# A prologue reordered: the queries' weight split between the context's pieces on GpSimd, the last norm factors later, the output weight's low half in two later pieces

## The chip, the cores and the metric

The kernel runs on one core of a Trainium2 chip. The time is the device time of one execution, in microseconds (us); of several runs the median is given. Engines are named as in the profile: PE (TensorE), DVE (VectorE), ACT (ScalarE), POOL (GpSimd), SP (the queue that issues most transfers).

## The reference

One layer of a gated cross-attention block with a mixture of experts, in float32, for 8 batches of 256 tokens of width 256 and a context of 120 rows per batch:

```python
x = x + tanh(g_xattn) * xattn(layernorm(x), ctx)     # 16 heads of 64
x = x + tanh(g_ffn) * moe(layernorm(x))              # 8 experts, width 1024, the best 2 per token
# xattn: q = x @ w_q; k, v = split(ctx @ w_kv)
#        softmax(q k^T / 8) v, then @ w_out + b_out
# moe:   logits = x @ Wr^T; gates of the two best of softmax(logits), scaled to sum 1
#        out = sum over the two of gate * (silu(x @ W1[e]^T) @ W2[e]^T)
```

## The kernel before, in words

Products are made in float16 with two halves: each operand is scaled by a power of two, its high half is the rounded value, its low half what the rounding left, and a product is three matmuls (high*high, high*low, low*high; helper `three`, L1660). So every weight has to be split before its first use in this form: ACT writes the high half (`weight_high`, L793), and VectorE (`weight_low`, L1185) or POOL (`weight_low`, L659) the low half. POOL works in WEIGHT_PARTS = 4 column pieces of two instructions each, L671 (scale in place) and L672 (subtract the high half); VectorE does a piece in one instruction, L1190. PIECES (L107) names the pieces: weight 0 is the context, 1 the keys' weight, 2 the queries', 3 the values', 4 the output's. The first batch's query, key and value products run in float32 straight from the raw weights (`plain`), since the split isn't ready; that is why POOL's `weight_low` also waits for those products before it scales the raw weight in place.

Each engine has a list of steps, written out by hand, in a loop over p; a step's argument says which batch it works on, and it does nothing outside its range. The order of a list is the order on that engine. Around the change:

- POOL (L722 to L769): in the first pass `norm_factors(b, 1)`, the context's low half and the second half of the queries' low half (columns 512 to 1023). In the next pass the low chunks of the first expert's two weights (`split_low`, L647, instructions L653 and L655 or L657), between them the softmax's low parts for units 0 and 1 of the first batch (`p_low`, L603, instruction L608, one for each of two heads' halves), then `norm_factors(b, 2)` (L546 to L565, eight short instructions, the second a power), which gives the layer norm's scale and shift for batches 3 to 7. Then the low parts of units 2 and 3, and the same again for the second expert and the second batch.
- ACT (L1006 to L1080): `exps` (L850) makes a unit's exponentials twice, in float32 and as the high half; it waits until POOL has made the low part of the unit before (`pT_low`). `norm_x` (L876) normalises a batch; for batch 3 and later it needs the third set of norm factors. `weight_sum` (L900) and `weight_diagonals` prepare the bound of an expert's weights.
- VectorE (L1527 to L1644): copies of low halves out of PE's banks (L1202, L1204), `norm_o` (L1380, instructions L1387 and L1390), which divides an attention output by its sum and so frees PE's one output bank, `row_max` (L1367), `split_low` (L1356), and `weight_low(p, 4, 0)`, the output weight's low half in one instruction, ahead of `norm_o(p, 1, 0)`.
- PE (L1967 to L2052): `q_product` of batch 1 waits for the low half of its half of the queries' weight, `k_product` and `v_product` of batch 1 for the whole context's (L1703, L1727, L1740). `values(b, u, t)` (L1884) waits for the low part of unit u and for the `norm_o` of the value product before it, as all share one bank. `out_product` (L1791) waits for the output weight's low half. `filler` makes matmuls that nobody reads.

After the attention's batches the tokens, sorted by expert, go through 39 expert tiles; their weights come back from device memory in 1 MB transfers. The change touches nothing there.

Of the kernel before, what the change touches and what calls it, by code (L numbers as in the profile page):

```python
# [17 lines left out]
B, N, D = 8, 256, 256  # L18
M = 120
HEADS, DH = 16, 64  # L20
INNER = HEADS * DH
# [67 lines left out]
WEIGHT_PARTS = 4  # L89
# [15 lines left out]


PIECES = (((M, B * M),), ((0, INNER // 2), (INNER // 2, INNER)), ((0, INNER // 2), (INNER // 2, INNER)),  # L107
          ((0, INNER // 2), (INNER // 2, INNER)), ((0, D),))


class Jobs:
# [62 lines left out]
def build(nc, x, ctxT, wq, wkv, wo, bo, gx, gf, w1, w2, wr, out, xn2_dram, table, w1_dram):  # L174
    ctx = ExitStack()
    with ctx:
# [356 lines left out]
        def _(pool):  # L533
# [122 lines left out]
                else:  # L656
                    pool.tensor_tensor(w2_part(q, 1, c), chunk, w2_part(q, 0, c), ALU.subtract).then_inc(w2_low[k], 1)  # L657

            def weight_low(b, i, j):  # L659
                if b:  # L660
                    return
                lo, hi = PIECES[i][j]
                raw = RAWS[i][:, :, lo:hi]
                pool.wait_ge(w_high[i][j], 1)

                for name in {1: ("K" + "ab"[j],), 2: (f"Q{2 * j}", f"Q{2 * j + 1}"), 3: ("V" + "ab"[j],)}.get(i, ()):
                    pool.wait_ge(job_full, JOBS.fulled(name, 0))
                n = (hi - lo) // WEIGHT_PARTS
                for c in range(0, hi - lo, n):
                    part = raw[:, :, c:c + n]  # L670
                    chain.link(pool.tensor_scalar(part, part, up[:, i:i + 1], None, ALU.mult))  # L671
                    ins = pool.tensor_tensor(half(i, 1, lo + c, lo + c + n), part, half(i, 0, lo + c, lo + c + n), ALU.subtract)  # L672
                    if c + n < hi - lo:
                        chain.link(ins)
                ins.then_inc(w_low[i][j], 1)

            def find_rows(b, late):
                if b != (EARLY_B, B)[late] - 1:
# [43 lines left out]
            for p in range(-8, B + 3):  # L722
                p_low(p + 6, 2, 1)
                scatter(p + 4, 1)
                norm2_factors(p + 5)
                p_low(p + 6, 3, 0)
                tile_add(p + 4, 2)
                p_low(p + 6, 3, 1)
                split_low(p + 7, 0, 1)
                tile_gather(p + 6, 2)  # L730
                tile_gather(p, 12)
                split_low(p + 7, 0, 3)
                norm_factors(p + 8, 0)
                p_low(p + 7, 0, 0)
                tile_add(p + 1, 4)
                find_rows(p + 1, 1)
                tile_gather(p + 6, 3)
                tile_add(p + 4, 3)
                tile_add(p + 1, 5)
                p_low(p + 7, 0, 1)  # L740
                tile_gather(p + 4, 9)
                find_rows(p + 4, 0)
                tile_add(p + 5, 0)
                constants(p + 8)
                split_low(p + 7, 1, 2)
                tile_add(p, 7)
                split_low(p + 7, 1, 3)
                p_low(p + 7, 1, 0)
                tile_gather(p + 6, 4)
                p_low(p + 7, 1, 1)  # L750
                tile_add(p + 1, 6)
                tile_add(p - 3, 8)
                norm_factors(p + 8, 1)
                tile_gather(p + 5, 6)
                tile_gather(p + 5, 7)
                tile_gather(p + 7, 0)
                tile_gather(p + 4, 10)
                weight_low(p + 8, 0, 0)
                residual(p + 6, 1)
                tile_gather(p + 6, 5)  # L760
                tile_add(p + 5, 1)
                residual(p + 6, 0)
                norm_factors(p + 7, 2)
                weight_low(p + 8, 2, 1)
                tile_gather(p + 7, 1)
                p_low(p + 7, 2, 0)
                tile_gather(p + 5, 8)
                scatter(p + 5, 0)
                tile_gather(p + 2, 11)  # L769
# [7 lines left out]
        def _(act):  # L777
# [220 lines left out]
            def tile_high(b, t):  # L998
                if b == B - 1:
                    xs_part(t, t % 2)  # L1000
# [5 lines left out]
            for p in range(-2, B + 21):  # L1006
                tile_hidden(p - 1, 0, 0)
                norm2(p - 2)
                tile_hidden(p - 14, 8, 0)
                split_high(p, 1, 1)  # L1010
                weight_high(p + 1, 1, 0)
                tile_hidden(p - 2, 2, 1)
                q_high(p + 1, 3)
                weight_max(p + 1, 3)
                tile_hidden(p - 1, 0, 1)
                exps(p, 0, 0)
                q_high(p + 1, 1)
                exps(p, 0, 1)
                split_high(p, 1, 0)
                k_high(p + 1, 0)  # L1020
                v_high(p, 1)
                weight_high(p, 3, 1)
                o_high(p - 1, 0, 0)
                exps(p, 1, 0)
                o_high(p - 1, 1, 1)
                norm_x(p + 2)
                exps(p, 1, 1)
                tile_hidden(p - 21, 9, 1)
                weight_high(p + 1, 1, 1)
                tile_high(p - 8, 6)  # L1030
                weight_high(p + 1, 2, 0)
                o_high(p - 1, 0, 1)
                tile_high(p - 2, 4)
                tile_hidden(p - 8, 4, 1)
                k_high(p + 1, 1)
                gate_ratio(p - 2)
                tile_high(p - 21, 10)
                weight_high(p, 4, 0)
                tile_high(p - 1, 2)
                tile_hidden(p - 13, 7, 1)  # L1040
                tanh_gates(p - 1)
                q_high(p + 1, 2)
                exps(p, 2, 0)
                exps(p, 2, 1)
                weight_sum(p + 1, 0)
                x_high(p + 2)
                tile_hidden(p - 8, 5, 0)
                tile_hidden(p - 3, 3, 0)
                weight_sum(p + 1, 1)
                weight_diagonals(p + 1)  # L1050
                exps(p, 3, 0)
                tile_hidden(p - 1, 1, 0)
                weight_high(p + 1, 3, 0)
                tile_hidden(p - 1, 1, 1)
                weight_max(p + 2, 1)
                tile_high(p, 0)
                tile_hidden(p - 10, 6, 1)
                exps(p, 3, 1)
                tile_high(p - 13, 9)
                tile_hidden(p - 10, 7, 0)  # L1060
                weight_high(p + 2, 0, 0)
                weight_high(p + 2, 2, 1)
                split_high(p + 1, 0, 0)
                tile_high(p, 1)
                tile_high(p - 1, 3)
                tile_hidden(p - 19, 8, 1)
                load_silu(p)
                o_high(p, 1, 0)
                v_high(p + 1, 0)
                tile_hidden(p - 20, 9, 0)  # L1070
                tile_hidden(p - 1, 2, 0)
                split_high(p + 1, 0, 1)
                tile_hidden(p - 6, 3, 1)
                tile_high(p - 5, 5)
                q_high(p + 2, 0)
                tile_hidden(p - 8, 5, 1)
                tile_high(p - 9, 8)
                tile_high(p - 8, 7)
                tile_hidden(p - 8, 6, 0)
                tile_hidden(p - 7, 4, 0)  # L1080
# [10 lines left out]
        def _(dve):  # L1091
# [431 lines left out]
            def tile_gated(b, t):  # L1523
                if b == B - 1:
                    y_gated(t, t % XG)

            for p in range(-3, B + 25):  # L1527
# [6 lines left out]
                slots(p - 2)  # L1534
                out_scale(p - 1)
                tile_scales(p, 0, 1)
                weight_low(p, 4, 0)
                tile_low(p - 3, 5)
                route(p - 2)
                tile_h_low(p - 24, 9, 0)  # L1540
# [26 lines left out]
                count_tiles(p - 2, 0, 1)  # L1567
                first_context(p + 2, 0)
                max_rows(p + 1, 0)
                x_stats(p + 2, 1)  # L1570
                weight_max(p + 3, 0)
                weight_scales(p + 1)
# [7 lines left out]
                row_max(p + 1, 2)  # L1580
                tile_low(p, 1)
                norm_o(p, 2, 1)
                tile_gated(p - 3, 2)
                split_low(p + 1, 0, 0)
                o_low(p, 1, 0)
# [71 lines left out]
        def _(pe):  # L1657
# [133 lines left out]
            def out_product(b, t, i):  # L1791
                if not 0 <= b < B:
                    return
                name = f"PJ{t}"
                dst = bank_free(name, b) if i == 0 else j_bank[JOBS.bank(name, b)]
                if b == 0:
                    pe.wait_ge(w_low[4][0], 1)
                pe.wait_ge(job_free, JOBS.freed(f"OT{t}" + "ab"[i], b))
                for ic in range(4 * i, 4 * i + 4):
                    for a, c in ((0, 0), (0, 1), (1, 0)):  # L1800
                        ins = pe.matmul(dst[:, 0:D], oT[t][:, a, ic, :], wos[:, c, ic, :], start=(ic + a + c == 0),  # L1801
                                        stop=(ic == IC - 1 and a == 1))
                if i:
                    ins.then_inc(job_full, 1)
# [308 lines left out]
```

## Time and profile before

| | us |
|---|---|
| median of 3 runs | 549.62 |
| lowest, highest run | 547.28, 551.62 |
| the profiled execution | 552.6 |
| its span, first to last instruction | 550.9 |
| PE busy in the span | 495.7 (90%) |
| POOL, ACT, DVE busy | 367.3, 370.7, 364.0 |

The rows further down come from the one profiled execution; their times count from the first instruction of its span. A busy time of PE counts matmuls that are pipelined, so it is no measure of how fast they run.

### The profile page before, as it was taken

The page shows a single profiled execution, that of the slowest core. Times are in us where ns is not written, and L with a number is a line of the kernel's source. Part 1 is how long each engine was busy: PE and PEld are TensorE (multiplying, and loading weights), DVE is VectorE, ACT ScalarE, POOL GpSimd, SP SyncE. Part 2 cuts the span into 40 slices and gives each one's busy share as a digit, 9 for nine tenths or more (in the row PEclk, how much of TensorE's full clock was granted, in tenths as well). Part 3 has the DMA queues.
Part 4 walks back from the last instruction along what each step waited for, and adds up shares of the span by engine and source line. Part 5 has one row for each costly group of instructions (what it writes and reads, how often), then busy time and mean ns, then how long its engine had stood idle before and what let it go on. Part 6 is the DMA issues. An engine that isn't in the chain of part 4 may idle for free.

```text
span 550.9 us, 17909 instructions
## 1 busy us (share of the span) xinstructions
PE 495.7 (90%) x6630; PEld 439.1 (80%) x6631; DVE 364.0 (66%) x858; ACT 370.7 (67%) x576; POOL 367.3 (67%) x385
## 2 busy tenths in 40 slices
PE   2888799999999999999496998999999999999994
PEld 2876688887888978787376886898898988989893
DVE  4797899898889989898995554553434444344441
ACT  1786999998989989889646365455454554555541
POOL 5399979798989899898978265523535445354343
PEclk9998889999999999999978799999999999999998
DMA  7952406172442516153257245876876867678622
GB/s 280 396 172 78 174 12 223 47 249 63 168 144 93 199 43 231 42 187 104 90 188 248 91 148 186 259 215 186 255 219 204 261 206 258 211 209 258 202 39 29
DMA packets 35042, 94.57 MB, mean 172 GB/s; under 512 B 4508, under 2 KB 24476, under 8 KB 27646
## 3 DMA queue, kind: packets, MB, share of 16 engines
q1 hardware_dynamic: 25812, 82.79, 43.1%
q0 software_dynamic: 8592, 10.81, 9.8%
q8 instruction: 40, 0.66, 0.5%
q10 hardware_dynamic: 576, 0.14, 0.1%
q14 instruction: 22, 0.17, 0.1%
HBM read 74.45 MB, written 19.28 MB: 170 GB/s over the span
## 4 chain that ended last, share of the span: by engine, by line
PE 63%; DVE 10%; ACT 8%; issue 7%; POOL 6%; DMA 2%; another core or an unknown queue 2%; POOLq 0%; ACTq 0%; SPq 0%; DVEq 0%
PE o_bank L1665 21%; PE st_bank L1665 19%; PE j_bank L1665 8%; PE j_bank L1801 3%; PE st_bank L1878 2%; PE j_bank L1761 2%; ACT w2s L906 2%; PE max_pair L1857 2%; ACT pT L863 2%; POOL w2s L671 2%; PE max_pair L1919 2%; DMA w2s<-in_wq 1%; PE j_bank L1825 1%; POOL stage L653 1%
## 5 line engine op out<-in xcount | busy, mean ns | idle before, releaser
L711 POOL DMA_INDIRECT out<-yt,row_of x39 | 63.8, 1637 | 111.8 <-DMA out<-yt,row_of 88.3
L1503 DVE SCALAR_TENSOR_TENSOR hT<-hf,h_scale,hT 128x512 f16<-128x512 f32 x78 | 58.5, 752 | 94.1 <-ACT hT L995 92.4
L1665 PE MATMUL st_bank<-xsT,w_tile 128*128 128x128 f16 x1872 | 115.4, 222 | 1.2 <-issue 1.0
L1665 PE MATMUL o_bank<-w2s,hT 128*128 x936 | 110.5, 274 | 4.2 <-issue 3.1
L1665 PEld LDWEIGHTS st_bank<-xsT,w_tile 128*128 128x128 f16 x1872 | 110.6, 100 | 3.8 <-issue 2.5
L1665 PEld LDWEIGHTS o_bank<-w2s,hT 128*128 128x128 f16 x936 | 89.7, 98 | 16.7 <-issue 6.4
L989 ACT ACTIVATE hf<-st_bank,z_scale 128x512 f32<-128x512 f32 x78 | 52.9, 679 | 46.9 <-PE st_bank L1665 37.8
L608 POOL TENSOR_TENSOR pT<-pT 120x512 f16<-120x512 f32 x64 | 77.0, 1214 | 7.3 <-ACT pT L863 7.0
L995 ACT ACTIVATE hT<-hf,h_scale 128x512 f16<-128x512 f32 x78 | 56.3, 722 | 12.4 <-ACT hf L989 4.5
L862 ACT ACTIVATE pT<-st_bank,exp_bias,logit_scale 120x512 f32<-120x512 f32 x64 | 50.2, 784 | 19.6 <-PE st_bank L1881 11.8
L653 POOL TENSOR_SCALAR stage<-stage,upw 128x512 f32<-128x512 f32 x32 | 56.7, 1773 | 0.1
L863 ACT ACTIVATE pT<-st_bank,exp_bias,logit_scale 120x512 f16<-120x512 f32 x64 | 50.3, 785 | 0.0
L700 POOL DMA_INDIRECT xg<-xn,row_of x39 | 39.1, 1002 | 11.3 <-issue 10.1
L627 POOL DMA_INDIRECT table<-entry,slot x32 | 32.2, 1006 | 21.4 <-DVE entry L1347 14.6
L1801 PE MATMUL j_bank<-wos,oT 128*128 128x256 f16 x384 | 46.0, 275 | 0.0
L970 ACT ACTIVATE xsT<-max_pair 128x256 f16<-128x256 f32 x39 | 14.8, 381 | 44.7 <-PE max_pair L1919 40.2
L1665 PE MATMUL o_bank<-v,pT 120*128 120x65 f16 x768 | 35.7, 197 | 10.2 <-DVE o L1390 8.2
L1665 PE MATMUL j_bank<-xnT,wqs 128*128 128x256 f16 x336 | 42.4, 278 | 2.5 <-issue 2.5
L1665 PEld LDWEIGHTS o_bank<-v,pT 120*128 120x128 f16 x768 | 30.6, 100 | 16.1 <-issue 14.5
L1801 PEld LDWEIGHTS j_bank<-wos,oT 128*128 128x128 f16 x384 | 36.8, 99 | 4.4
L1665 PEld LDWEIGHTS j_bank<-xnT,wqs 128*128 128x128 f16 x336 | 32.6, 100 | 7.5 <-issue 3.2
L1367 DVE TENSOR_REDUCE max_pair<-max_pair 128x8 f32<-128x960 f32 x32 | 37.0, 1155 | 0.0
(218 smaller groups left out, 949.9 us busy)
## 6 DMA issues: line engine op xcount, KB each, us to landing
w_tile<-w_split SPq DMA_DIRECT2D x39, 1024.0 KB
stage<-in_w SPq DMA_DIRECT2D x16, 1024.0 KB, 5.3
w_split<-w_hi SPq DMA_DIRECT2D x8, 512.0 KB, 2.8
w_split<-stage SPq DMA_DIRECT2D x8, 512.0 KB, 3.9
out<-x SPq DMA_DIRECT2D x17, 128.0 KB
xin<-in_x SPq DMA_DIRECT2D x8, 256.0 KB
w2s<-in_wkv SPq DMA_DIRECT2D x2, 1024.0 KB, 13.0
xres<-in_x SPq DMA_DIRECT2D x16, 128.0 KB
```

Of the source, the lines that this page charges most:

```text
L608: pool.tensor_tensor(pT[g % 2][:, 1, h, :], pT32[:, h, :], pT[g % 2][:, 0, h, :], ALU.subtract).then_inc(pT_low[h], 1)
L653: chain.link(pool.tensor_scalar(chunk, chunk, upw[q % 2][:, i:i + 1], None, ALU.mult))
L700: pool.indirect_dma_start(out=xg[t % XG][:], out_offset=None, in_=xn2_dram[0:rows], in_offset=bass.IndirectOffsetOnAxis(row_of[:, t:t + 1] ...
L711: pool.indirect_dma_start(out=out[0:rows], out_offset=bass.IndirectOffsetOnAxis(row_of[:, t:t + 1], 0), in_=yt[t % XG][:], in_offset=None, ...
L862: nc.scalar.activation(pT32[:, h, :], st_bank[h][0:M, :], ACT.Exp, bias=exp_bias[0:M], scale=logit_scale[0:M])
L863: nc.scalar.activation(pT[g % 2][:, 0, h, :], st_bank[h][0:M, :], ACT.Exp, bias=exp_bias[0:M], scale=logit_scale[0:M]).then_inc(exp_done[h ...
L989: nc.scalar.activation(hf[par][:, cols], z_bank[a][:], ACT.Silu, scale=z_scale[:, bass.ds(t, 1)]).then_inc(silu_done, 1)
L995: nc.scalar.activation(hT[par][:, 0, 4 * a:4 * a + 4, :], hf[par][:, cols].rearrange("p (c n) -> p c n", c=4), ACT.Copy, scale=h_scale[:, ...
L1367: ins = nc.vector.tensor_reduce(both[:, t].rearrange("p (h c) -> p h c", h=2), max_pair[:, :, 0:HP * M].rearrange("p h (c m) -> p h c m", ...
L1503: nc.vector.scalar_tensor_tensor(out=hT[par][:, 1, 4 * a:4 * a + 4, :], in0=hf[par][:, 512 * a:512 * a + 512].rearrange("p (c n) -> p c n" ...
L1665: ins = pe.matmul(out, lhs[i](a), rhs[i](c), start=(i == 0 and a + c == 0), stop=(i == n - 1 and a == 1))
L1801: ins = pe.matmul(dst[:, 0:D], oT[t][:, a, ic, :], wos[:, c, ic, :], start=(ic + a + c == 0), stop=(ic == IC - 1 and a == 1))
```

## The change

It reorders steps and cuts one weight in two.

- POOL: the context's low half stops after two of its four column pieces, the second half of the queries' weight follows, then the context's other two pieces. `norm_factors(b, 2)` moves from between the softmax's low parts of units 1 and 2 of the first batch to behind those of unit 3, ahead of the second expert's chunks.
- The output weight has two pieces of 128 columns each. ACT makes its two high halves one behind the other at the old place. VectorE makes the first low half behind the copy of the second batch's row maxima (`max_rows`), the second behind `norm_o(p, 2, 1)`, instead of one ahead of `norm_o(p, 1, 0)`. PE's `out_product` waits for both.

```diff
@@ -105,7 +105,7 @@
 
 
 PIECES = (((M, B * M),), ((0, INNER // 2), (INNER // 2, INNER)), ((0, INNER // 2), (INNER // 2, INNER)),
-          ((0, INNER // 2), (INNER // 2, INNER)), ((0, D),))
+          ((0, INNER // 2), (INNER // 2, INNER)), ((0, D // 2), (D // 2, D)))
 
 
 class Jobs:
@@ -656,7 +656,7 @@
                 else:
                     pool.tensor_tensor(w2_part(q, 1, c), chunk, w2_part(q, 0, c), ALU.subtract).then_inc(w2_low[k], 1)
 
-            def weight_low(b, i, j):
+            def weight_low(b, i, j, parts):
                 if b:
                     return
                 lo, hi = PIECES[i][j]
@@ -666,13 +666,14 @@
                 for name in {1: ("K" + "ab"[j],), 2: (f"Q{2 * j}", f"Q{2 * j + 1}"), 3: ("V" + "ab"[j],)}.get(i, ()):
                     pool.wait_ge(job_full, JOBS.fulled(name, 0))
                 n = (hi - lo) // WEIGHT_PARTS
-                for c in range(0, hi - lo, n):
+                for c in range(n * parts[0], n * parts[1], n):
                     part = raw[:, :, c:c + n]
                     chain.link(pool.tensor_scalar(part, part, up[:, i:i + 1], None, ALU.mult))
                     ins = pool.tensor_tensor(half(i, 1, lo + c, lo + c + n), part, half(i, 0, lo + c, lo + c + n), ALU.subtract)
                     if c + n < hi - lo:
                         chain.link(ins)
-                ins.then_inc(w_low[i][j], 1)
+                if parts[1] == WEIGHT_PARTS:
+                    ins.then_inc(w_low[i][j], 1)
 
             def find_rows(b, late):
                 if b != (EARLY_B, B)[late] - 1:
@@ -726,6 +727,7 @@
                 p_low(p + 6, 3, 0)
                 tile_add(p + 4, 2)
                 p_low(p + 6, 3, 1)
+                norm_factors(p + 6, 2)
                 split_low(p + 7, 0, 1)
                 tile_gather(p + 6, 2)
                 tile_gather(p, 12)
@@ -755,13 +757,13 @@
                 tile_gather(p + 5, 7)
                 tile_gather(p + 7, 0)
                 tile_gather(p + 4, 10)
-                weight_low(p + 8, 0, 0)
+                weight_low(p + 8, 0, 0, (0, 2))
                 residual(p + 6, 1)
                 tile_gather(p + 6, 5)
                 tile_add(p + 5, 1)
                 residual(p + 6, 0)
-                norm_factors(p + 7, 2)
-                weight_low(p + 8, 2, 1)
+                weight_low(p + 8, 2, 1, (0, WEIGHT_PARTS))
+                weight_low(p + 8, 0, 0, (2, WEIGHT_PARTS))
                 tile_gather(p + 7, 1)
                 p_low(p + 7, 2, 0)
                 tile_gather(p + 5, 8)
@@ -1036,6 +1038,7 @@
                 gate_ratio(p - 2)
                 tile_high(p - 21, 10)
                 weight_high(p, 4, 0)
+                weight_high(p, 4, 1)
                 tile_high(p - 1, 2)
                 tile_hidden(p - 13, 7, 1)
                 tanh_gates(p - 1)
@@ -1534,7 +1537,6 @@
                 slots(p - 2)
                 out_scale(p - 1)
                 tile_scales(p, 0, 1)
-                weight_low(p, 4, 0)
                 tile_low(p - 3, 5)
                 route(p - 2)
                 tile_h_low(p - 24, 9, 0)
@@ -1567,6 +1569,7 @@
                 count_tiles(p - 2, 0, 1)
                 first_context(p + 2, 0)
                 max_rows(p + 1, 0)
+                weight_low(p, 4, 0)
                 x_stats(p + 2, 1)
                 weight_max(p + 3, 0)
                 weight_scales(p + 1)
@@ -1580,6 +1583,7 @@
                 row_max(p + 1, 2)
                 tile_low(p, 1)
                 norm_o(p, 2, 1)
+                weight_low(p, 4, 1)
                 tile_gated(p - 3, 2)
                 split_low(p + 1, 0, 0)
                 o_low(p, 1, 0)
@@ -1794,7 +1798,8 @@
                 name = f"PJ{t}"
                 dst = bank_free(name, b) if i == 0 else j_bank[JOBS.bank(name, b)]
                 if b == 0:
-                    pe.wait_ge(w_low[4][0], 1)
+                    for j in range(2):
+                        pe.wait_ge(w_low[4][j], 1)
                 pe.wait_ge(job_free, JOBS.freed(f"OT{t}" + "ab"[i], b))
                 for ic in range(4 * i, 4 * i + 4):
                     for a, c in ((0, 0), (0, 1), (1, 0)):
```

## Rows read from the trace of the kernel before

**Rows 1.** Busy time by stretches; columns: stretch, length, engines' busy time, granted clock, transfers.

```profile
23.38:61.44 38.06, 34.14 (x451) 27.82 (x450) 32.76 (x69) 30.82 (x44) 35.95 (x36) 0.96 0.48 164
...
47.00:48.00 1.00, 1.00 (x7) 0.73 (x5) 0.00 (x0) 0.10 (x1) 1.00 (x2) 0.50 0.00 0
...
70.00:100.00 30.00, 29.87 (x448) 26.04 (x446) 26.89 (x58) 28.53 (x46) 24.07 (x20) 0.97 0.37 128
```

**Rows 2.** The chain of waits around 60 us: start, us, what.

```profile
62.24 2.35 DVE wos L1190
```

**Rows 3.** Timeline of POOL: start, us, line, operation, out and in.

```profile
31.38 1.33 POOL L671 TENSOR_SCALAR w2s<-w2s,up 128x420 f32<-128x420 f32 x1
...
36.88 0.92 POOL L671 TENSOR_SCALAR w2s<-w2s,up 128x256 f32<-128x256 f32 x1
...
45.03 1.56 POOL L653 TENSOR_SCALAR stage<-stage,upw 128x512 f32<-128x512 f32 x1
...
50.56 2.34 POOL L608 TENSOR_TENSOR pT<-pT 120x512 f16<-120x512 f32 x2
...
58.71 2.73 POOL L608 TENSOR_TENSOR pT<-pT 120x512 f16<-120x512 f32 x2
61.53 0.27 POOL L557 TENSOR_SCALAR ln_a<-mv 128x10 f32<-128x10 f32 x1
61.89 1.98 POOL L558 TENSOR_TENSOR ln_a<-ln_a,minus_half 128x10 f32<-128x10 f32 x1
...
66.02 2.27 POOL L608 TENSOR_TENSOR pT<-pT 120x512 f16<-120x512 f32 x2
...
73.17 1.16 POOL L608 TENSOR_TENSOR pT<-pT 120x512 f16<-120x512 f32 x1 [0.18 <-ACT pT L863]
74.31 2.09 POOL L653 TENSOR_SCALAR stage<-stage,upw 128x512 f32<-128x512 f32 x1
...
81.33 2.26 POOL L608 TENSOR_TENSOR pT<-pT 120x512 f16<-120x512 f32 x2
...
89.55 2.27 POOL L608 TENSOR_TENSOR pT<-pT 120x512 f16<-120x512 f32 x2
```

**Rows 4.** Timeline of PE, with idle time before an instruction in brackets.

```profile
45.15 4.18 PE L1665 MATMUL j_bank<-xnT,wqs 128*128 128x256 f16 x24 [2.45 <-issue]
...
61.61 0.54 PE L1665 MATMUL o_bank<-v,pT 120*128 120x65 f16 x12
...
65.89 0.82 PE L1665 MATMUL o_bank<-v,pT 120*128 120x65 f16 x12 [3.27 <-DVE o L1390]
...
70.60 0.40 PE L1778 MATMUL j_bank<-diag,onesb 128*128 128x258 bf16 x1
...
76.26 2.79 PE L1665 MATMUL j_bank<-xnT,wqs 128*128 128x256 f16 x24
...
84.31 0.53 PE L1665 MATMUL o_bank<-v,pT 120*128 120x65 f16 x12
...
91.45 1.48 PE L1801 MATMUL j_bank<-wos,oT 128*128 128x256 f16 x12
```

**Rows 5.** Timeline of ACT.

```profile
31.78 0.60 ACT L838 ACTIVATE qT<-j_bank 128x512 f16<-128x512 f32 x1 [0.48 <-PE j_bank L1671]
...
64.55 0.82 ACT L863 ACTIVATE pT<-st_bank,exp_bias,logit_scale 120x512 f16<-120x512 f32 x1
...
86.12 1.09 ACT L884 ACTIVATE xin<-xin,ln_shift,ln_scale 128x256 f32<-128x256 f32 x2
```

**Rows 6.** Timeline of VectorE (DVE).

```profile
68.93 1.27 DVE L1190 SCALAR_TENSOR_TENSOR wkvs<-w2s,up,wkvs 128x1024 f16<-128x1024 f32 x1
...
74.88 0.68 DVE L1202 TENSOR_TENSOR oT<-j_bank,oT 128x512 f16<-128x512 f32 x1
...
85.44 1.48 DVE L1356 SCALAR_TENSOR_TENSOR w2s<-stage,upw,w2s 128x512 f16<-128x512 f32 x1
...
87.78 0.73 DVE L1356 SCALAR_TENSOR_TENSOR w2s<-stage,upw,w2s 128x512 f16<-128x512 f32 x1
```

## The prediction

> **What bounds the kernel now.** First the busy time by stretches: from 70 us on PE is busy 29.87 of 30 us, so a delay or a gain that reaches PE there stays to the end; in 23.4 to 61.4 us it is POOL that hardly rests, 35.95 of 38.06 us, with only the short steps between chained instructions left out [rows 1]. Next the chain of waits, for what set the pace there: it leaves POOL, stands for 2.35 us in VectorE's low half of the output weight, and comes to PE at 65.89 [rows 2, 4]. Then the timelines, engine by engine. POOL's shows the order: the context's last two pieces from 31.38 to 36.88, the query weight's second half from 36.88 to 45.03, the expert weight's chunks from 45.03, the softmax's low parts at 50.56 and 58.71, the last norm factors from 61.53 to 66.02 [rows 3]. PE's shows two holes: 2.45 us ahead of 45.15, where the third query product of the second batch waits for the end of POOL's query weight, and 3.27 us ahead of 65.89 [rows 4]. The granted clock is 0.50, the lower of its two levels, in 47 to 48 us, after the first hole [rows 1]; the 24 query matmuls took 4.18 us there and 2.79 us at 76.26 [rows 4].
>
> **The change part by part.** I follow each edit to what waits next, in the time of the profiled execution (span 550.9, execution 552.6; the runs' median is 549.62, 3.0 below it). So I work out a difference and set it on the median.
>
> *The query weight between the context's pieces.* No instruction is added. POOL comes to the query weight at 31.38 instead of 36.88. There it newly waits for the first batch's last query product, which read the raw weight; behind the wait stand all of POOL's later instructions. ACT's copy of that product, which PE released, starts at 31.78 [rows 5], so the wait is 0.40. The four query pieces take 8.15 (36.88 to 45.03), the two late context pieces 5.50 (31.38 to 36.88) [rows 3]: query weight done at 39.9, context at 45.4, 0.4 later than POOL was through before. PE ends its column scores at 42.7 [rows 4] and goes straight on: the hole of 2.45 is gone, and with it the slow clock, 4.18 - 2.79 = 1.39. The key products, which need the whole context, come at about 47.5, after 45.4, so this wait does not bite. PE is then 3.8 ahead. That buys nothing yet: the next things PE waits for are POOL's softmax low parts, now at 52.9 + 0.4 and 61.4 + 0.4 [rows 3]. The first value product of unit 1, at 61.61 before [rows 4], comes at 61.85. PE's lead of 3.8 is spent as idle time ahead of the two, the larger part, some 2.5, ahead of the second. Net: 0.2 lost. Bounds: 0.2 won if the wait is nothing, 0.7 lost if a piece also meets one of VectorE's instructions as a chunk did (2.09 against 1.56 [rows 3]).
>
> *The output weight's low half.* Its 2.35 on VectorE [rows 2] stood ahead of the norm that frees PE's only output bank. From its end at 64.59 to PE's 65.89 are 1.30, for a query copy and that norm; the copy now comes earlier, so I take 0.9. With the value product's 0.54 [rows 4]: 61.85 + 0.54 + 0.9 = 63.3, a gain of 2.6 where the hole was 3.27. The exponentials behind it on ACT ended at 65.37 [rows 5]; released by POOL's 61.85, two of about 0.7 (0.82 with their overlap) end at 63.2, 2.2 sooner. PE's product of the weight maxima, 5.23 behind, moves from 70.60 [rows 4] to about 68.4. So far 2.1 are won. But the two halves return on VectorE at 68.5 and 72.9, each 1.27 like the value weight's piece of the same size [rows 6], in a stretch where VectorE is close to full (26.89 of 30 us from 70 on [rows 1]). The copy at 74.88 that frees the bank for the next query product [rows 6] moves to 74.88 - 2.6 + 2.54 = 74.8; with its 0.68 PE has that product at 75.5 instead of 76.26 [rows 4]. Of the 2.1 some 0.7 remain; bounds 0 and 2.1. ACT's high half in two pieces adds one instruction, 0.1 by its overlap. The first reader of the low half is PE's output product at 91.45 [rows 4], over 15 us after the second half: the added wait costs nothing. If that cover went, PE would stand there with value products and scores queued behind it, as long as the half is late. No moved step issues a transfer; SP's stores and loads of the expert weights follow POOL's chunks and shift with them.
>
> *The last norm factors.* Eight POOL instructions, 4.49 us from 61.53 to 66.02 [rows 3]; I take 4.0 to 4.5, as one of them met VectorE's long instruction. Their first reader, the fourth batch's normalisation on ACT at 86.12 [rows 5], comes over 9 us after their new end of at most 72.2 + 4.5 = 76.7: the delay is covered; without the cover ACT, and behind it the exponentials, would wait for them. Out of the old place they win nothing: POOL then waits for ACT's exponentials of unit 3, and the end of the low part at 74.33 (73.17 + 1.16) [rows 3] comes earlier only by ACT's 2.1, at 72.2. In the new place they stand ahead of the second expert's chunks, with the next batch's softmax low parts queued behind these on POOL. The pair of chunks took 7.02 (74.31 to 81.33) there and 5.53 at 45.03 [rows 3]; the low parts 2.26. So the pair is ready between 72.2 + 4.0 + 5.5 + 2.3 = 84.0 and 72.2 + 4.5 + 7.0 + 2.3 = 86.0, before 83.59. PE wanted it at 84.31 [rows 4], and would now want it at 83.6. I take 85.3, nearer to the slow pair since VectorE's split instructions still fall beside it. PE then goes on at 85.3 instead of 84.31: **1.0 us slower**, bounds 0.3 faster and 1.7 slower.
>
> Behind that point POOL needs 8.2 from pair to pair of low parts (81.33 to 89.55 [rows 3]), and PE 8.5 to the value product behind its output product of 91.45 (84.31 to about 92.8 [rows 4]), so POOL falls no further behind, and PE, which is full from 70 on, carries the 1.0 to the end. Sum: 552.6 + 1.0 = 553.6 for the profiled execution, 549.62 + 1.0 = **550.6** for the median.
>
> A rule against it, weighed beside the sum: VectorE's split at 85.44 took 1.48 and its twin at 87.78 took 0.73 [rows 6]; the longer one began while a two-input POOL instruction was running. But the output weight's 2.35 [rows 2] began inside POOL's power instruction (61.89, 1.98 long [rows 3]) and is no longer than two pieces of 1.27. The Trainium skill, page "SBUF — State Buffer", section "SBUF: two separate sides", says that the second port pair is locked for a whole instruction by whichever of the two engines starts first and that the other stands still. The trace agrees with it at 85.44 and not at 62.24; by that rule the time would be rival 2's, by the row at 62.24 the forecast's.
>
> **The rivals.**
> 1. *The gain survives.* POOL's chunks take 5.5 and the factors 4.0, the low parts are there when PE comes, and VectorE finds room for the halves. For it: the pair at 45.03 did take 5.53. Against it: VectorE was in POOL's way at 74.31, and still is. PE keeps between 0.7 and 2.1: about 1.4 faster, 548.2.
> 2. *The two engines hold each other up* (slower). The power instruction of the moved norm factors (1.98 [rows 3]) runs where VectorE's second half of the output weight starts, so that one waits, and then holds POOL for its 1.27. POOL's low parts come at 85.3 + 1.27 = 86.6: 2.3 slower, 551.9. It decides from the point on where the half begins inside the power instruction and stands until its end.
> 3. *The slow clock comes at a worse place* (slower). PE's new holes, 2.5 ahead of 61.85 and 1.7 ahead of 85.3, bring the lower level as the hole of 2.45 did; after the first, PE waits for others anyway, after the second every matmul counts, 1.39 more by the 24 matmuls of [rows 4]. 1.0 + 1.4 = 2.4 slower, 552.0. For it: the hole of 2.45 was followed by the low level [rows 1]. Against it: the second is shorter.
> 4. *The change does not do what it says*: the third query product also waits for a bank or a copy. PE's hole stays, but as it was spent anyway the sum is the forecast's.
>
> **How the numbers follow.** Forecast (with rival 4) 0.50, gain survives 0.22, mutual hold 0.10, slow clock 0.18. Predicted 550.6. The cases reach from 2.1 faster to 2.4 slower, 547.5 to 552.0; the median of three runs that lie 4.3 apart (547.28 to 551.62) is itself uncertain by 1 to 2, so the range is 546.5 to 554.0. One per cent, 5.5 us, is about what a measurement of this kernel can tell. No case comes to it by itself: a gain of more would need both old holes and both slow clocks (2.45 + 3.27 + 1.39, and more behind the second) to be kept, 0.07; a loss of more needs rivals 2 and 3 together and more, 0.07; within 0.86.
>
> **What would show it.** Right: no hole at 42.7 to 45.2, full clock there; POOL's query pieces from about 31.8, context done near 45.4; a hole of PE of 2 to 3 us before the first value product at about 61.8; PE's next value product near 63.3; the last norm factors at about 72 to 76; the second batch's first value product after 84.3, waiting for POOL. Wrong: POOL through its low parts of unit 1 much before 61.8, or the second batch's first value product at 83.6 or earlier with POOL already done, or a low clock behind it.

## The result, and the profile after

The changed kernel took 554.18 us in the median of 26 runs, the kernel before, timed beside it, 550.08 (26 runs), so the medians lie 4.1 apart. The ratio is 1.0088, 95% interval 1.0052 to 1.0123, so 2.9 to 6.8 us slower, best value 4.8. This ratio and all that follow leave out executions over 1.5% above the fastest of their kernel, so they differ a little from the quotients of the medians (1.0075 here). A second measurement (below) gave 1.0072, 1.0037 to 1.0108. The forecast was 1.0 slower.

The profiled execution of the changed kernel happens to be a short one (550.89 us, span 549.0; its runs lie between 546 and 561), and that of before a long one (552.6), so its end can't be set against that of before. Two things in it can. One is the stretch in which the change works: it is measured here from POOL's first context piece, ahead of which nothing was changed, to PE's last batch of input transposes in the attention: 193.4 us before, 196.5 after, 196.7 in a second profile of the changed kernel. The other is what stands in this stretch. The first context piece of before:

```profile
26.35 1.36 POOL L671 TENSOR_SCALAR w2s<-w2s,up 128x420 f32<-128x420 f32 x1
```

After, it starts at 25.57, so 0.78 is to be added to times of after before they are held against [rows 1 to 6]; "aligned" means that it is done. POOL's timeline after:

```profile
25.57 1.35 POOL L671 TENSOR_SCALAR w2s<-w2s,up 128x420 f32<-128x420 f32 x1
...
31.22 0.92 POOL L671 TENSOR_SCALAR w2s<-w2s,up 128x256 f32<-128x256 f32 x1 [0.72 <-PE j_bank L1675]
32.22 1.08 POOL L672 TENSOR_TENSOR wqs<-w2s,wqs 128x256 f16<-128x256 f32 x1
...
36.30 1.76 POOL L672 TENSOR_TENSOR wqs<-w2s,wqs 128x256 f16<-128x256 f32 x1
...
39.19 1.38 POOL L672 TENSOR_TENSOR wqs<-w2s,wqs 128x256 f16<-128x256 f32 x1
40.55 1.33 POOL L671 TENSOR_SCALAR w2s<-w2s,up 128x420 f32<-128x420 f32 x1
...
53.65 1.56 POOL L653 TENSOR_SCALAR stage<-stage,upw 128x512 f32<-128x512 f32 x1
...
60.12 2.27 POOL L608 TENSOR_TENSOR pT<-pT 120x512 f16<-120x512 f32 x2
...
70.60 1.16 POOL L608 TENSOR_TENSOR pT<-pT 120x512 f16<-120x512 f32 x1 [5.23 <-ACT pT L865]
71.94 1.15 POOL L608 TENSOR_TENSOR pT<-pT 120x512 f16<-120x512 f32 x1 [0.18 <-ACT pT L865]
73.18 0.27 POOL L557 TENSOR_SCALAR ln_a<-mv 128x10 f32<-128x10 f32 x1
73.53 1.98 POOL L558 TENSOR_TENSOR ln_a<-ln_a,minus_half 128x10 f32<-128x10 f32 x1
...
77.45 1.57 POOL L653 TENSOR_SCALAR stage<-stage,upw 128x512 f32<-128x512 f32 x1
79.11 1.16 POOL L655 TENSOR_TENSOR stage<-stage,w_hi 128x512 f16<-128x512 f32 x1
80.25 2.53 POOL L653 TENSOR_SCALAR stage<-stage,upw 128x512 f32<-128x512 f32 x1
...
83.98 2.26 POOL L608 TENSOR_TENSOR pT<-pT 120x512 f16<-120x512 f32 x2
```

The reader is to follow two chains. The first, from the first context piece to the end of the low parts of unit 1, took 61.44 - 26.35 = 35.1 before [rows 3] and takes 62.39 - 25.57 = 36.8 now. It has grown by 1.7: a wait of 0.72; the four query pieces 9.33 (31.22 to 40.55) against 8.15; the pair of chunks ahead of the low parts 6.47 (53.65 to 60.12) against 5.81 (50.56 + 2.34 to 58.71); against these the low parts, 2.27 for 2.73, and 0.4 less in all the other pieces together. The second chain is the norm factors (73.18 to 77.45, 4.3), the next pair of chunks (to 83.98, 6.5) and the second batch's low parts (2.26): ready at 86.24.

PE's timeline after, with the idle time before in brackets:

```profile
41.84 2.79 PE L1669 MATMUL j_bank<-xnT,wqs 128*128 128x256 f16 x24
...
53.77 0.82 PE L1669 MATMUL o_bank<-v,pT 120*128 120x65 f16 x12 [2.53 <-issue]
54.40 2.59 PE L1669 MATMUL j_bank<-ctxs,wkvs 128*128 128x120 f16 x24
...
62.48 0.53 PE L1669 MATMUL o_bank<-v,pT 120*128 120x65 f16 x12 [1.28 <-issue]
...
63.84 0.53 PE L1669 MATMUL o_bank<-v,pT 120*128 120x65 f16 x12 [0.36 <-DVE o L1393]
...
69.34 0.27 PE L1782 MATMUL j_bank<-diag,onesb 128*128 128x258 bf16 x1 [0.88 <-DVE mT L1265]
...
76.65 2.79 PE L1669 MATMUL j_bank<-xnT,wqs 128*128 128x256 f16 x24 [0.66 <-DVE oT L1205]
...
86.34 0.52 PE L1669 MATMUL o_bank<-v,pT 120*128 120x65 f16 x12 [1.45 <-POOL pT L608]
...
87.17 1.42 PE L1669 MATMUL j_bank<-ctxs,wkvs 128*128 128x120 f16 x24
```

The hole ahead of the query product is gone, and that product runs at the full clock. The hole of 3.27 ahead of 65.89 [rows 4] has shrunk to 0.36. In their place stand 2.53 and 1.28 ahead of the first two value products, where PE waits for POOL's low parts, and 1.45 ahead of the second batch's first. Aligned, PE is at 63.26 for the product that came at 61.61, at 64.62 for 65.89, at 77.43 for 76.26 and at 87.12 for 84.31 [rows 4]: 2.8 late, and 3.1 at the end of the stretch.

Busy time by stretches, columns as in [rows 1]: the lower clock level behind the hole of 2.53, and the full one from 70 on, where PE is now busy 26.46 of 30 instead of 29.87 and VectorE 28.17 instead of 26.89.

```profile
54.00:57.00 3.00, 3.00 (x38) 2.82 (x37) 2.34 (x5) 2.41 (x5) 2.92 (x3) 0.50 0.54 174
70.00:100.00 30.00, 26.46 (x381) 22.19 (x379) 28.17 (x54) 25.20 (x38) 26.65 (x26) 1.00 0.33 118
```

VectorE's timeline after, the instructions that meet POOL's:

```profile
31.50 1.27 DVE L1193 SCALAR_TENSOR_TENSOR wkvs<-w2s,up,wkvs 128x1024 f16<-128x1024 f32 x1
...
36.26 1.27 DVE L1193 SCALAR_TENSOR_TENSOR wqs<-w2s,up,wqs 128x1024 f16<-128x1024 f32 x1
...
38.76 1.28 DVE L1193 SCALAR_TENSOR_TENSOR wkvs<-w2s,up,wkvs 128x1024 f16<-128x1024 f32 x1
...
69.23 1.28 DVE L1193 SCALAR_TENSOR_TENSOR wos<-w2s,up,wos 128x1024 f16<-128x1024 f32 x1
...
70.88 0.90 DVE L1298 TENSOR_SCALAR pw<-pw 128x2 uint32<-128x2 uint32 x1
...
74.06 1.28 DVE L1193 SCALAR_TENSOR_TENSOR wos<-w2s,up,wos 128x1024 f16<-128x1024 f32 x1
...
79.52 1.83 DVE L1193 SCALAR_TENSOR_TENSOR wkvs<-w2s,up,wkvs 128x1024 f16<-128x1024 f32 x1
```

Held against POOL's rows: the query piece at 36.30 starts 0.04 behind VectorE's at 36.26. It lasts 1.76 where its like takes 0.68: it is held until just before VectorE's ends at 37.53, and then takes its own 0.7. The one at 39.19 meets the one at 38.76 in the same way. At 79 it goes to and fro: VectorE's 79.52 starts inside POOL's two-input 79.11 and is 0.55 longer than its likes; POOL's 80.25 starts inside VectorE's and is 0.96 longer than the one at 77.45.

### The profile page after: what moved, and what is told of

The parts are those of the page before. It is cut to its first block and busy times, and to the rows that moved or that the text cites. A ratio compares the mean times of both kernels' runs of the same rounds, so it can differ in the third digit from the quotient of the medians.

```text
span 549.0 us, 17914 instructions
## 1 busy us (share of the span) xinstructions
PE 490.5 (89%) x6630; PEld 433.9 (79%) x6631; DVE 365.1 (66%) x859; ACT 371.4 (68%) x577; POOL 370.9 (68%) x385
## 5 line engine op out<-in xcount | busy, mean ns | idle before, releaser
L712 POOL DMA_INDIRECT out<-yt,row_of x39 | 65.7, 1686 | 108.2 <-DMA out<-yt,row_of 87.5
L1669 PE MATMUL st_bank<-xsT,w_tile 128*128 128x128 f16 x1872 | 113.6, 221 | 1.3 <-issue 0.6
L1669 PEld LDWEIGHTS st_bank<-xsT,w_tile 128*128 128x128 f16 x1872 | 108.8, 99 | 4.1 <-issue 1.9
L1669 PE MATMUL o_bank<-v,pT 120*128 120x65 f16 x768 | 34.8, 196 | 14.7 <-DVE o L1393 7.5
L1669 PE MATMUL j_bank<-xnT,wqs 128*128 128x256 f16 x336 | 41.0, 273 | 0.7 <-DVE oT L1205 0.7
L1669 PEld LDWEIGHTS j_bank<-xnT,wqs 128*128 128x128 f16 x336 | 31.9, 98 | 5.1 <-DVE oT L1205 0.8
```

Of the source, the lines that this page charges most:

```text
L712: pool.indirect_dma_start(out=out[0:rows], out_offset=bass.IndirectOffsetOnAxis(row_of[:, t:t + 1], 0), in_=yt[t % XG][:], in_offset=None, ...
L1669: ins = pe.matmul(out, lhs[i](a), rhs[i](c), start=(i == 0 and a + c == 0), stop=(i == n - 1 and a == 1))
```

## The experiments

Each kernel was timed, 6 or 12 runs of it, beside the kernel before on the same chip, the first four experiments on one chip and all later ones on another. The table sorts them; "chain" is POOL's, from the first context piece to the end of unit 1's low parts, "stretch" as above, both from one profiled execution.

| kernel | ratio to before (95%) | chain | stretch |
|---|---|---|---|
| before | 1 | 35.1 | 193.4 |
| the change | 1.0088 (1.0052 to 1.0123) | 36.8 | 196.5 |
| the change again | 1.0072 (1.0037 to 1.0108) | 36.9 | 196.7 |
| change, norm factors at the old place | 1.0112 (1.0069 to 1.0155) | 36.5 | 196.6 |
| change, norm factors in a gap | 1.0038 (1.0004 to 1.0072) | 36.5 | 195.1 |
| change, output weight as before | 1.0120 (1.0069 to 1.0171) | 38.9 | 201.0 |
| query split alone | 1.0061 (1.0024 to 1.0097) | 38.9 | 195.5 |
| norm factors alone | 1.0023 (0.9985 to 1.0061) | 34.7 | 197.9 |
| output weight alone | 1.0006 (0.9962 to 1.0050) | 34.8 | 194.5 |
| output weight, norm factors in the gap | 1.0032 (0.9969 to 1.0094) | 34.6 | 193.6 |
| change, GpSimd relieved | 1.0016 (0.9987 to 1.0046) | 31.9 | 193.3 |
| change, relieved, norm factors in the gap | 0.9943 (0.9910 to 0.9977) | 31.8 | 191.3 |
| as the last, query weight unsplit | 0.9991 (0.9952 to 1.0030) | 34.9 | 195.4 |
| before, GpSimd relieved | 1.0008 (0.9979 to 1.0036) | 34.8 | 193.4 |

**Undoing the parts.** The first four runs weighed three theories: that POOL's order is what costs, that the output weight's halves on VectorE cost, or that the loss lies behind the attention. First the norm factors back at their old place:

```diff
                 p_low(p + 6, 3, 1)
-                norm_factors(p + 6, 2)
...
                 residual(p + 6, 0)
+                norm_factors(p + 7, 2)
```

> The changed kernel with the last norm factors back between the softmax's low parts of units 1 and 2. Measure, beside the time: the stretch from POOL's first context piece to PE's transposes of the last batch, 193.4 us in the kernel before and 196.5 in the changed one (3.1 longer). Theory 1 (POOL's order is all of it: the norm factors ahead of the second expert's chunks): the stretch is back at 193.4 and the time at that of the kernel before. Theory 2 (VectorE's two halves of the output weight make PE late even without POOL): only PE's wait of 1.45 for POOL ahead of the second batch's first value product goes, and the stretch is 195.0 to 195.4; the time stays 1.5 to 2 above the kernel before. Theory 3 (the loss lies behind the attention): the stretch falls as in one of these, and the time stays over 2 above.

Nothing was won: 196.6 for 196.5, which is the number of neither theory 1 nor theory 2. At the old place the factors make POOL late for unit 2, and PE waits for it at a value product of the first batch instead of at the second's:

```profile
68.27 0.81 PE L1669 MATMUL o_bank<-v,pT 120*128 120x65 f16 x12 [2.56 <-POOL pT L608]
```

So the moved factors, which my forecast held for the whole loss, are no dearer, in this kernel, at the new place than they would be at the old one. Next they went where POOL waits for ACT anyway, 5.23 long in the trace after, between the low parts of units 2 and 3:

```diff
+                norm_factors(p + 6, 2)
                 p_low(p + 6, 3, 0)
                 tile_add(p + 4, 2)
                 p_low(p + 6, 3, 1)
-                norm_factors(p + 6, 2)
```

> The changed kernel with the last norm factors between the softmax's low parts of units 2 and 3, where POOL waited 5.23 us for ACT in the changed kernel. They take 4.4, so they should cost POOL nothing there. Theory 1: stretch 193.4 or a little less. Theory 2: 195.0, as in the kernel with the norm factors put back but up to 0.3 shorter, because the low parts of unit 2 are not late. Under both PE no longer waits for POOL ahead of the second batch's first value product.

1.4 of the 3.1 came back: PE's wait of 1.45 for POOL at the second batch is gone. The ratio fell from 1.0088 to 1.0038, though the two intervals overlap. The 195.1 is theory 2's number. What remained, 1.7, is also about what POOL's first chain had grown by (36.5 against 34.6 to 35.1), so this run alone can't choose between the two. Then the output weight as before, with the query split kept:

```diff
-          ((0, INNER // 2), (INNER // 2, INNER)), ((0, D // 2), (D // 2, D)))
+          ((0, INNER // 2), (INNER // 2, INNER)), ((0, D),))
...
+                weight_low(p, 4, 0)
                 tile_low(p - 3, 5)
```

> The changed kernel with the output weight's low half as before, in one instruction ahead of the norm of unit 1. VectorE stood idle there for 2.13 us in the changed kernel, waiting for POOL by way of PE, so the 2.35 should be nearly hidden. Theory 1: POOL still hands over the second batch's low parts at the same time, PE waits longer there (about 3 instead of 1.45), and the stretch stays at 196.2 to 196.5. Theory 2: VectorE's waits go (0.88 ahead of the weight maxima, 1.28 and 0.66 behind), and the stretch falls by 1.5 to 2.5, to 194 to 195.

The stretch grew to 201.0, far over both theories. The split alone, with both other parts as before, does the same to the chain:

> Of the change only the queries' weight between the context's pieces; norm factors and output weight as before. Theories 1 and 2: what is lost comes from the other two parts, the stretch is 193.0 to 193.8, within 0.4 of the kernel before, and the time within 0.2 per cent of it: PE's hole ahead of the query products is gone and comes again ahead of the value products, which wait for POOL. Were it the split itself that costs (POOL's wait of 0.72 and its meetings with VectorE), the stretch would be 194.5 or more.

Its stretch of 195.5 and its ratio of 1.0061 are the case in which the split itself costs. What takes the chain from 36.8 to 38.9 in both is one meeting. In the kernel with the split alone, VectorE, POOL and PE:

```profile
58.72 2.50 DVE L1192 SCALAR_TENSOR_TENSOR wos<-w2s,up,wos 128x2048 f16<-128x2048 f32 x1
```

```profile
59.02 4.31 POOL L608 TENSOR_TENSOR pT<-pT 120x512 f16<-120x512 f32 x2
```

```profile
63.44 0.82 PE L1667 MATMUL o_bank<-v,pT 120*128 120x65 f16 x12 [3.52 <-issue]
```

The split lets VectorE come to the output weight earlier and POOL to unit 1's low parts later, so that the first starts 0.30 ahead of the second, and the low parts take 4.31 where they take 2.27 in the changed kernel: 2.04 more, about the rest of VectorE's instruction. PE stands for 3.52. So the output weight's later place in the change is what keeps this collision out. What VectorE's halves cost by themselves these two runs can't show, as taking them back brings the collision in. The 201.0 has a second part that the split alone has not: with the factors at the new place PE also waits for POOL at the second batch, and the key products behind that wait take 2.61 where they take 1.42 in the changed kernel at 87.17.

```profile
87.65 0.82 PE L1667 MATMUL o_bank<-v,pT 120*128 120x65 f16 x12 [4.19 <-POOL pT L608]
...
89.17 2.61 PE L1667 MATMUL j_bank<-ctxs,wkvs 128*128 128x120 f16 x24
```

**One part at a time, from before.** The next runs set theory A (POOL's first chain paces the prologue) against B (VectorE's halves cost) and C (the loss comes later). The norm factors alone, and the output weight alone, each with its own lines of the diff and no others:

> The kernel before with only the last norm factors moved behind unit 3's low parts. Theory A (GpSimd's chain of work from its first context piece paces the prologue; the query split lengthens it, the moved factors add about 1 behind it, the output weight's later halves cost next to nothing): first context piece to the end of unit 1's low parts unchanged at about 35, first context piece to PE's last batch of transposes 194.4 (193.4 before, 196.5 after), time 1 us over before. Theory B (the later halves on VectorE are what costs): 193.4, time as before.

> The kernel before with only the output weight's low half in two later pieces. Theory A: GpSimd's chain to unit 1's low parts about 35, the stretch to the last transposes 192.0 to 193.4, time 0 to 1.5 us under before, since the hole of 3.27 ahead of PE's value product goes and GpSimd is not made longer. Theory B: 194.5 or more, time 1 to 3 us over before.

The chain stayed at 34.7 and 34.8 in both, as theory A said: only kernels with the split have a longer one. The stretches were 3.5 and at least 1.1 over what A expected. The factors alone leave PE the same hole of 4.19 at the second batch, and behind it the key products take 2.61 again. So a stretch can grow by 4.5 with POOL's first chain as before, by POOL's work in front of the second batch alone. The time, 1.0023, shows less of it than the one profiled execution.

```profile
44.39 2.78 PE L1666 MATMUL j_bank<-xnT,wqs 128*128 128x256 f16 x24 [2.45 <-issue]
...
85.86 0.82 PE L1666 MATMUL o_bank<-v,pT 120*128 120x65 f16 x12 [4.19 <-POOL pT L608]
...
87.38 2.61 PE L1666 MATMUL j_bank<-ctxs,wkvs 128*128 128x120 f16 x24
```

With the output weight alone, PE's next query product waits for VectorE, which has the two halves, 2.5 together, to do in this part of its list:

```profile
76.71 2.79 PE L1668 MATMUL j_bank<-xnT,wqs 128*128 128x256 f16 x24 [1.56 <-DVE oT L1204]
```

Aligned (its first context piece starts at 25.46) that is 77.60 against 76.26 [rows 4]: what the hole of 3.27 gives, VectorE takes back, and more. The stretch, 194.5, is theory B's. In the measured time there is no difference (1.0006, interval 0.9962 to 1.0050): neither B's loss of 1 to 3 us nor A's gain shows there, and the interval excludes neither. With the factors in the gap besides:

> The kernel before with the output weight's later halves, and with the last norm factors between the softmax's low parts of units 2 and 3 (without the query split). Theory A: GpSimd's chain to unit 1's low parts about 35, the stretch 192.5, time 1 us under before. Theory B: 194.5 or more, time over before.

The time, 1.0032, has an interval too wide to tell the two apart. The stretch, 193.6, is between their numbers. It bears on what was left over above: this kernel is the one with the factors in the gap, less the split. With the split the chain is 36.5 and the stretch 195.1, without it 34.6 and 193.6. So the halves are there in both, and the 1.5 goes with the split. In the times (1.0038 and 1.0032) this difference doesn't show.

**Relieving POOL.** If the first chain paces the changed kernel, work taken from it must shorten the time. Two of the first expert's four chunks went to VectorE, which makes one in a single instruction:

```diff
+MOVED = ((0, 3), (1, 2))
...
-                if not 0 <= q < E:
+                if not 0 <= q < E or (q == 0 and (i, k) in MOVED):
                     return
                 pool.wait_ge((w1_high, w2_high)[i][k // 2], q + 1)
...
                 split_low(p + 1, 0, 2)
+                split_low(p + 1, 0, 3)
...
+                split_low(p + 1, 1, 2)
                 norm_o(p + 1, 0, 0)
```

> The changed kernel, but of the first expert's four chunks on GpSimd two (one of each weight) are made by VectorE, in its idle time ahead of 44 us and ahead of 54.6 us; the same results, GpSimd some 5 us less to do up to unit 1's low parts. Theory A: first context piece to the end of unit 1's low parts 32 to 33.5 instead of 36.8, the stretch to the last transposes 193.5 or less instead of 196.5, time 3 us under the changed kernel. Theory C (GpSimd's chain has nothing to do with it, the loss comes later): stretch and time as the changed kernel's, 196.5.

It did: chain 31.9, stretch 193.3 (3.2 less), ratio 1.0016 (0.9987 to 1.0046) for 1.0088, or for 1.0072 (1.0037 to 1.0108) when the change was timed again on this chip. One wait of PE for POOL was left, 1.46 at the second batch. The last four runs, on one chip, put this cure together with the gap, with and without the split, and on the kernel before:

> The changed kernel once more, on the chip of the three others, so that they can be set against it directly. Both theories: first context piece to PE's last batch of transposes 196.5, time 3 to 6 us over the kernel before.

> The changed kernel with both cures: two of the first expert's chunks on VectorE, and the last norm factors between the softmax's low parts of units 2 and 3. If GpSimd's order is all that the loss was: GpSimd's chain to unit 1's low parts about 32, no wait of PE for GpSimd at the second batch's first value product, the stretch to the last transposes 191.5 to 192.5 (193.3 with the first cure alone, less the 1.4 that the second brought), time 4 to 5 us under the changed kernel and about 1 under before. If the two cures hit the same wait, 193.3 and as before.

> As the last one, but the query weight unsplit, behind the whole context as before. If the split is worth something once GpSimd is relieved: PE's hole of 2.45 ahead of the query product stays and the stretch is 1 to 2 over the last one's, 193 to 194. If the split never pays: 192 or less.

> The kernel before with only the two chunks of the first expert on VectorE. If GpSimd paced the kernel before too: the stretch 191 to 192 instead of 193.4. If there PE's holes for the query weight and for the output weight's long low half set the pace (2.45 and 3.27), as I hold: 193 to 194, time as before within 1 us.

The two cures together beat both kernels: 547.64 us in the median, where the change took 554.03 and the kernel before 550.69. PE in the relieved kernel with the factors in the gap; the wait for POOL ahead of the second batch's first value product is gone:

```profile
72.65 2.79 PE L1674 MATMUL j_bank<-xnT,wqs 128*128 128x256 f16 x24 [1.21 <-DVE oT L1208]
...
80.92 0.52 PE L1674 MATMUL o_bank<-v,pT 120*128 120x65 f16 x12
```

On the kernel before the same relief is worth nothing (1.0008, 193.4), as expected: there PE's hole for the query weight comes first, and POOL only waits for what PE makes late. PE and POOL of that kernel:

```profile
43.83 4.40 PE L1671 MATMUL j_bank<-xnT,wqs 128*128 128x256 f16 x24 [2.29 <-issue]
...
64.80 0.82 PE L1671 MATMUL o_bank<-v,pT 120*128 120x65 f16 x12 [3.27 <-DVE o L1394]
```

```profile
56.53 1.57 POOL L611 TENSOR_TENSOR pT<-pT 120x512 f16<-120x512 f32 x1 [2.16 <-ACT pT L867]
```

So the split does what it is written for, and it seems to pay once POOL has the time: with the relief and the gap, 0.9943 with it and 0.9991 without it. These two intervals overlap, so the gain of the split itself is not shown beyond doubt. The stretch without it, 195.4, is 4.1 longer than with it, which is over what either theory said; its query product ran at the lower clock (4.31 for 2.79), so up to 1.5 of that may be the clock's.

## Why the prediction was wrong

The direction and the path held, the size did not: 1.0 forecast, 4.0 to 4.8 measured, 2.8 visible at the second batch's first value product. In part the direction was luck: the forecast laid its whole 1.0 on the moved norm factors and let the split cost nothing in the end, while some 1.5 of the 3.1 in the stretch go with the split.

*The query weight between the context's pieces: the step that failed.* The vanished hole, the full clock and the spent lead came as written. But POOL "0.4 later" was 1.7, and the first value product of unit 1 came 1.65 later (63.26 for 61.61), where "0.2 lost" was forecast with an upper bound of 0.7. The wait was 0.72 for 0.40. The four query pieces I took over at their old 8.15, and in their new place they take 9.33. The 8.15 already held two meetings with VectorE, of 0.4 and 0.7:

```profile
37.89 1.07 POOL L672 TENSOR_TENSOR wqs<-w2s,wqs 128x256 f16<-128x256 f32 x1
...
40.08 1.38 POOL L672 TENSOR_TENSOR wqs<-w2s,wqs 128x256 f16<-128x256 f32 x1
```

In the new place there are three, of 0.4, 1.1 and 0.7 (32.22, 36.30, 39.19), beside VectorE's pieces of other weights (31.50, 36.26, 38.76). My upper bound allowed for one more meeting of 0.5; the one more was 1.1, and the pair of chunks behind grew by another 0.7. A step that is moved past other engines' work need not keep its duration. The lead was spent in two holes as forecast, the larger ahead of the first value product and not of the second.

*The output weight's low half.* The hole of 3.27 went. Aligned, the product came at 64.62: 1.3 won, where 2.6 were forecast, as POOL's 1.4 (63.26 for 61.85) came off it. The weight maxima came at 70.12 for the forecast's 68.4, the query product at 77.43 for 75.5, 1.9 late where POOL's part is 1.4. The remaining gain of 0.7 seems mis-sized also by itself: in its one profile the output weight alone brought that product 1.3 later than before, a loss.

*The last norm factors.* Their own terms were right: 4.3 (4.0 to 4.5 forecast), chunks 6.5 (5.5 to 7.0), low parts 2.26. They started at 73.96 aligned, not at 72.2, since everything ahead was late by the first step. So PE came at 87.12 for 85.3. What failed here is the account: the 1.0 was to be the price of the move, but with the factors at the old place the stretch is the same (196.6). What saves time is a place where POOL waits anyway. That the pair of chunks then sets the end was as forecast, and so was what follows: POOL fell no further behind, and there was no low clock behind 86.

*The rule.* What the rows of the new runs say, first. VectorE's weight pieces take both their tensors from SBUF, the on-chip memory, and not from PE's banks. In these runs they and POOL's two-input instructions don't work at once: whichever starts later stands until 0.15 to 0.2 before the other's end (36.30, 39.19 and 79.52 above; 59.02 in the kernel with the split alone, 2.04). POOL's one-input instruction at 80.25 stood as well, as VectorE's had begun before it. The Trainium skill, page "SBUF — State Buffer", section "SBUF: two separate sides", has it as an exclusive lock that is held for a whole instruction; the traces agree with it in these five places. They don't agree where POOL's instruction comes first and is its power of 10 columns or has one input: the half at 74.06 starts inside the power at 73.53 and takes its plain 1.28, and VectorE's piece at 31.50 starts inside POOL's 31.22 and takes 1.27. There the measurement decides. The prediction put the row at 62.24 against the rule as a whole; it is one of these exceptions, and says nothing of the places where the rule was to bite.

*The rivals.* The mutual hold (rival 2) is what happened, but not at the place that I gave it: there the half did not wait (1.28 at 74.06). The low clock (rival 3) came after the hole of 2.53, where PE waits for POOL next anyway, and not after 1.45; with the norm factors alone it came behind the hole of 4.19. The gain of rival 1 did not survive in the change; with POOL relieved and the factors in the gap the kernel is 3.1 us faster than before. Rival 4 did not come: the hole is gone.

*What stays open.* The stretch accounts for 3.1 and 3.3 of the two measured losses of 4.8 and 4.0; the rest lies within their intervals. Behind the attention the profiled executions differ by several us from run to run with the same code (324.6 from the last transposes to PE's end before, 319.8 and 321.3 in the two profiles of the change), so a remainder of 1 us can't be placed there. That POOL's time is what costs is shown by taking work off it: with the gap, 0.9943 for 1.0072 on one chip, clear of both intervals, while the same relief does nothing for the kernel before. How the loss divides between the split, the factors and the halves is read from single profiles alone; in the times the intervals are too wide for it.

## What to carry to other kernels

A hole in one engine's time is worth closing only as far as the next engine in line can follow: list who is late next, and by how much, before counting the hole as a gain. When a step moves, price it again at its new neighbours, above all on GpSimd and VectorE, where a two-input instruction of one waits out the other's; a bound that allows for one short meeting is too tight if four pieces are moved. A good place for off-path work is a wait that the trace already shows, here POOL's 5.2 us for ACT's exponentials, and a test that a chain paces a kernel is to take work from it and see the time follow.

## What the runs showed that was not expected

After nearly the same hole of PE ahead of the query product, 2.29 to 2.46, its 24 matmuls ran at the full clock in three profiles (2.78 with the norm factors alone, the output weight alone, and that with the gap) and at the lower of the two clock levels in three others (4.18 before, 4.31 and 4.40 in the two relieved kernels with the weight unsplit). So the 1.39 that the prediction gave to the slow clock there is a price that not every execution pays, and a stretch read from one profile is uncertain by about that much.

Small one-input instructions of VectorE are held too: in the changed kernel the one of 128x2 elements took 0.90 at 70.88, until the end of POOL's low part that began at 70.60. In the kernel before, at 71.50 with POOL idle beside it, it took 0.17.
